# Attention and feed-forward sandwich on 8 cores: waits attached to matmuls, four value pieces moved to the last head pair, gates in quarters, slots normalized before masks

### What is the reference?

```python
x = x + layernorm(attn(layernorm(x)))          # x: (4, 4096, 1024), f32
x = x + layernorm(ffn(layernorm(x)))

def attn(t):                                   # 16 heads of 64, causal
    t = rmsnorm(t, norm_w)
    q, (k, v) = t @ Wq, split(t @ Wkv)
    p = softmax(causal(q @ k.T * 64 ** -0.5))
    out = sigmoid(t @ Wg)[..., None] * (p @ v) # one gate per token and head
    return out @ Wout

def ffn(t):                                    # int32 weights (3072 x 1024) / 127
    return (silu(t @ w_gate.T) * (t @ w_up.T)) @ w_down.T
```

### Which lines change?

Four things. In `project` and `weighted` the separate wait instructions of TensorE go, and the same semaphore is waited for in the first matmul of the piece or of the tile. The last four value pieces of the last pair, so far computed during the pair before it, are computed in batches 0 to 3 of the last pair itself, a whole piece in each; the pair before spreads 16 pieces over its 36 batches. The sigmoid's add and reciprocal run on a quarter of the gates in each of the first four batches, in place of all at once. VectorE normalizes a finished slot before it masks the tiles of the batch at hand.

```diff
+NLATE = 4
+def units_by_batch(n):
+    return [min(2 * n, -(-2 * n * (b + 1) // BATCHES_PER_GROUP))
+            for b in range(BATCHES_PER_GROUP)]
+UNITS_BY_BATCH = units_by_batch(NPIECE)
+UNITS_BEFORE_LAST = units_by_batch(NPIECE - NLATE)
...
     if g + 1 >= NG:
-        return []
-    u0 = UNITS_BY_BATCH[b - 1] if b else 0
-    return [(g + 1, u // 2, u % 2) for u in range(u0, UNITS_BY_BATCH[b])]
+        return [(g, NPIECE - NLATE + b, half) for half in range(2)] if b < NLATE else []
+    upto = UNITS_BEFORE_LAST if g + 2 == NG else UNITS_BY_BATCH
+    u0 = upto[b - 1] if b else 0
+    return [(g + 1, u // 2, u % 2) for u in range(u0, upto[b])]
...
             def project(g, n, half):
-                seq = NPIECE * g + n
+                evacuated = NPIECE * g + n - (1 if g == 0 else 0)
...
-                    if g == 0:
-                        if n >= 2:
-                            t.wait_ge(proj_ev, seq - 1)
-                    else:
-                        t.wait_ge(proj_ev, seq)
...
+                            if q == 0 and dc == 0 and evacuated > 0:
+                                i._wait_ge(proj_ev, evacuated)
...
+                        if dc == 0 and evacuated > 0:
+                            i._wait_ge(proj_ev, evacuated)
...
             def weighted(b):
                 if nb == 0 and g:
-                    t.wait_ge(proj_ev, NPIECE * (g + 1))
+                    t.wait_ge(proj_ev, NPIECE * (g + 1) - (NLATE if g == NG - 1 else 0))
...
-                    if i >= 2 * j:
-                        t.wait_ge(mask_ok, 2 * slot + (i - 2 * j) + 1)
-                    else:
-                        t.wait_ge(exp_ok, tile + 1)
+                    if i == 0 and g == NG - 1 and j >= NSB - NLATE:
+                        t.wait_ge(proj_ev, NPIECE * g + NKQ + j + 1)
...
+                                if kk == 0 and h == 0 and s == (1 if half else 0):
+                                    if i >= 2 * j:
+                                        m._wait_ge(mask_ok, 2 * slot + (i - 2 * j) + 1)
+                                    else:
+                                        m._wait_ge(exp_ok, tile + 1)
...
                         if unit == 0:
                             t.wait_ge(w_cv, WINDEX[("wo", DC - 1)] + 1)
+                            t.wait_ge(proj_ev, NPIECE * NG)
...
             def normalize_slot(g, j, chain):
+                if g == 0:
+                    v.wait_ge(gate_ok, j // 2 + 1)
...
             for b in range(NBATCH):
+                if slot_of(b - 2):
+                    chain = normalize_slot(*slot_of(b - 2), chain)
                 if slot_of(b):
                     apply_masks(b)
-                if b == 0:
-                    v.wait_ge(gate_exp, 1)
-                    v.tensor_scalar(gflat, gflat, 1.0, None, ALU.add).then_inc(dve_chain, 1)
+                if b < 4:
+                    some = gflat[:, 4 * H * b:4 * H * (b + 1)]
+                    if b == 0:
+                        v.wait_ge(gate_exp, 1)
+                    v.tensor_scalar(some, some, 1.0, None, ALU.add).then_inc(dve_chain, 1)
                     chain += 1
                     v.wait_ge(dve_chain, chain)
-                    v.reciprocal(gflat, gflat).then_inc(gate_ok, 1)
-                    v.wait_ge(gate_ok, 1)
-                if slot_of(b - 2):
-                    chain = normalize_slot(*slot_of(b - 2), chain)
+                    v.reciprocal(some, some).then_inc(gate_ok, 1)
```

More of the change, by code:

```diff
@@ L50 @@
 NKQ = 12
-UNITS_BY_BATCH = [min(2 * NPIECE, -(-2 * NPIECE * (b + 1) // BATCHES_PER_GROUP))
-                  for b in range(BATCHES_PER_GROUP)]
+NLATE = 4
[4 more added lines that the diff above has]
+UNITS_BEFORE_LAST = units_by_batch(NPIECE - NLATE)
 WUNITS = [("w", 0, k) for k in (1, 2, 0)] + [("wg",)]
```

### What did one profiled run look like?

How to read it: one execution, slowest core, us unless ns; L and a number is a source line. 1 busy time by engine, 2 the same in 40 slices (tenths; PEclk the granted TensorE clock), 3 DMA queues, 4 the chain that set the end, 5 groups by cost and what they waited for, 6 DMA issues and landing times.

```text
span 1254.1 us, 31324 instructions; the slowest of 8 cores (1247.5 to 1254.1 us)
## 1 busy us (share of the span) xinstructions
PE 1197.1 (95%) x12544; PEld 707.1 (56%) x12544; DVE 458.7 (37%) x909; ACT 672.6 (54%) x764; POOL 281.6 (22%) x392
## 2 busy tenths in 40 slices
PE   3899999999999999999989989999999999999997
PEld 2665766758667586675855544444444444444443
DVE  5963243332433324343247546412221221222122
ACT  5968888888888888888966621111211121112111
POOL 4352222222221223110025777300000000000001
PEclk9999999999999999999989999999999999999999
DMA  9964554545543454530032237631542154215401
GB/s 287 290 207 119 169 150 136 156 136 174 152 145 140 136 194 133 179 124 9 7 111 73 79 135 251 215 101 51 169 153 97 60 171 154 85 68 168 152 26 59
DMA packets 70813, 170.03 MB, mean 136 GB/s; under 512 B 24208, under 2 KB 24464, under 8 KB 70672
## 3 DMA queue, kind: packets, MB, share of 16 engines
q1 hardware_dynamic: 70672, 168.04, 41.8%
HBM read 136.55 MB, written 27.26 MB: 131 GB/s over the span
## 4 chain that ended last, share of the span: by engine, by line
PE 87%; DVE 5%; issue 2%; POOL 2%; DMA 2%; ACT 0%; DVEq 0%; SPq 0%; POOLq 0%; ACTq 0%
PE ps L807 26%; PE ps L624 13%; PE ps L829 12%; PE ps L706 11%; PE ps L674 11%; PE ps L614 9%; PE ps L716 3%; DMA xt<-x 2%; DVE bst_sb L911 1%; PE ps L792 1%; DVE bsr L1001 1%; POOL x L537 1%; DVE rg L989 1%; PE ps L726 0%; DVE on L993 0%
## 5 line engine op out<-in xcount | busy, mean ns | idle before, releaser
L870 ACT ACTIVATE pt<-ps 128x1024 bf16<-128x1024 f32 x576 | 529.5, 975 | 115.0 <-PE ps L674 104.8
L807 PE MATMUL ps<-x2t,gu 128*128 128x512 bf16 x1536 | 334.5, 379 | 0.4 <-DVE x2t L1021 0.4
L807 PEld LDWEIGHTS ps<-x2t,gu 128*128 128x128 bf16 x1536 | 149.7, 98 | 178.7 <-issue 0.5
L889 ACT ACTIVATE sil<-ps 128x512 bf16<-128x512 f32 x96 | 57.4, 598 | 296.3 <-PE ps L807 296.3
L706 PEld LDWEIGHTS ps<-vg,pt 128*128 128x128 bf16 x4352 | 168.6, 98 | 67.8 <-issue 36.9
L706 PE MATMUL ps<-vg,pt 128*128 128x65 bf16 x4352 | 185.8, 193 | 15.6 <-DVE on L993 11.5
L624 PE MATMUL ps<-xatt,wsl 128*128 128x512 bf16 x768 | 194.6, 383 | 3.2 <-DVE kt L937 1.5
L674 PE MATMUL ps<-qt,kt 64*128 64x256 bf16 (+1 forms) x2304 | 170.4, 267 | 1.7 <-ACT pt L870 1.7
L1085 DVE TENSOR_TENSOR hT<-sil,ps 128x512 bf16<-128x512 bf16 x96 | 66.0, 688 | 251.5 <-ACT sil L889 251.5
L829 PE MATMUL ps<-wd,hT 128*128 128x512 bf16 x720 | 156.1, 379 | 0.0
L614 PE MATMUL ps<-wsl,xatt 128*128 128x128 bf16 x2048 | 134.9, 219 | 3.1 <-DVE qt L939 3.1
(11 more groups left out here) (57 smaller groups left out, 648.8 us busy)
## 6 DMA issues: line engine op xcount, KB each, us to landing
gu<-gub SPq DMA_DIRECT2D x96, 512.0 KB, 3.3
xt<-x SPq DMA_DIRECT2D x32, 512.0 KB, 6.3
stage<-wqkv SPq DMA_DIRECT2D x24, 512.0 KB, 5.5
stage<-wgate SPq DMA_DIRECT2D x24, 512.0 KB, 6.5
stage<-wup SPq DMA_DIRECT2D x24, 512.0 KB, 6.7
gub<-wbf SPq DMA_DIRECT2D x48, 256.0 KB, 5.9
stage<-wdown SPq DMA_DIRECT2D x24, 512.0 KB, 5.7
rowbuf<-x SPq DMA_DIRECT2D x16, 512.0 KB, 4.2
```

What stands on the lines that cost most here:

```text
L807: m = t.matmul(ps[:, 2 * (n % 2) + w, :], gu[:, n % 4, w, dc, :], x2t[:, c, dc, :], start=(dc == 0), stop=(dc == DC - 1))
L870: a.activation(out=dst, in_=src, func=AF.Exp, scale=0.125)._wait_ge(qk_ok, tile + 1).then_inc(exp_ok, 1)
L889: a.activation(out=sil[:, n % 2, :], in_=ps[:, 2 * (n % 2), :], func=AF.Silu, scale=DEQ).then_inc(silu_ok, 1)
```

### How long did it take before?

| | before |
|---|---|
| median of 3 executions | 1258.49 us (1258.0 to 1311.9) |
| the profiled execution | 1255.86 us, span 1254.1 us on its slowest core |
| spans of the 8 cores | 1247.5 to 1254.1 us |
| TensorE matmul busy | 1197.1 us (95%) |
| ScalarE busy | 672.6 us (54%) |
| VectorE busy | 458.7 us (37%) |
| GpSimd busy | 281.6 us (22%) |
| chain that ended last | 87% TensorE, 5% VectorE, 2% DMA, 2% GpSimd |

### What did the forecast say?

The prediction took TensorE to bound the middle pairs narrowly; moved pieces -2 us, order and gates -5 us and waits -3 us sum to -10 us, giving 1249 us, range 1238 to 1259.

### Did it help?

Run time went down by 0.9%.

The changed kernel takes 1245.59 us (median of four runs, 1243.07 to 1246.13), before 1258.24 us beside it: a ratio of 0.991, 95% interval 0.9897 to 0.9923, that is 11 us less, inside the forecast range and near its 1249 us. Ratios, intervals and mean clocks leave out executions in which the cores of one die ran longer at a lower granted clock, as one of the four before did (1311.9 us).

A forecast was written before the change was run, and what follows sets the result against it.

The forecast's parts named there:

- TensorE sets the pace in the middle pairs: Middle pairs: TensorE bounds narrowly, 2.05 us for a batch with one half piece, against ScalarE's 1.95 us.
- A batch that loses its only half piece falls just to 1.95 us: Emptied batches of the pair before the last: four fall to 1.95 us, -0.4 us; moved pieces net -2 us.
- Filling batches 0 to 3 of the last pair costs 4.0 us and gives back at least 1.7 us of slow clock: Last pair, batches 0 to 3: whole pieces add 4.0 us; busy TensorE regains at least 1.7 us at output projection.
- The order of slots and masks takes a third of the 11.5 us of waits for normalized slots: Once in a pair, the new order saves, a third of 11.5 us in all; with a microsecond for gates, -5 us.
- Waits: 0.01 us for each of 288 batches, 3 us: All 288 batches: the removed wait instructions of TensorE save 0.01 us each, -3 us.
- The feared way to the slower side: Each of 576 tiles loses some 0.1 us of early weight load: about +55 us, 1310 us; over 2% slower 0.03.

### Why the sum came out right and three of its terms did not

The main cause of the measured 11 us (ratio 0.991, interval 0.9897 to 0.9923) is two things of like weight. The waits of the weighted sums, put into their first matmuls, alone make the kernel 5.4 us faster (0.994 to 0.9973), and the moved pieces alone 3.9 us (0.9958 to 0.998). VectorE's part alone (finished slots normalized before masks, gates by quarters) is worth 2.6 us (0.9967 to 0.9991), but in the idle start of the last pair, which the moved pieces fill, so it need not add to the rest. Pairs and steps count from 0 here; a step is the time from the first score of one batch to that of the next, pair 6 is the one that loses the pieces and pair 7 the last.

- **TensorE sets the pace in the middle pairs.** Right. Taking eight half pieces from pair 6 and changing nothing else shortened it from 76.00 to 71.48 us; in the whole change it takes 69.93, and the waits moved alone account for some 0.7 of this. The feed-forward stage took 519.5 us before and after, untouched as forecast.
- **"A batch that loses its only half piece falls just to 1.95 us", ScalarE's time for two tiles; so moved pieces bring a net 2 us.** Wrong in the bound: the pieces moved alone brought 3.9 us. The emptied batches fell from 1.91-2.02 to 1.05-1.16 us, and the batch after each gave 0.3 us or so of that back: two steps of 1.94 and 2.95 us became 1.05 and 2.30. ScalarE's 1.95 us is a bound on the mean of the batches, not on each one: in the kernel the scores have three pairs of banks, so TensorE can run ahead, and ScalarE's 72 tiles of a pair take 66 us of the 76 (528.8 us in eight pairs). Part of what the bound had left out was lost again: moved alone, the pieces made six steps in which a slot starts longer, one by 0.65 us and five by 0.14 to 0.20.
- **Filling batches 0 to 3 of the last pair costs 4.0 us and gives back at least 1.7 us of slow clock.** Right, and the clock gave back more: in the whole change 7.49 us became 11.64 (+4.15), and the two steps after them fell from 8.70 to 5.94 us (-2.76). That the clock, and not the moving, does this was shown by filling the same batches with 128 useless matmuls: the kernel then took 1.0013 of its time (1.0 to 1.0025), not the 4 us more that the filled batches alone would cost, and the first output projection took 1.90 us. Before, the granted clock had been 0.69 over 9 us behind a stretch in which TensorE was busy for 6.1 of 9 us; after the change it is 1.00. The Trainium skill, "TensorE: Matmul & The Clock Gate", section "What's actually happening", says that the throttled state is the default and that activity releases it; this trace agrees, with 3.60 us for eight matmuls behind the idle stretch and 1.90 us once it is filled.
- **The order of slots and masks takes a third of the 11.5 us of waits for normalized slots, in every pair, and the gates give 1 us, 5 us in all.** Wrong. With VectorE's part alone pairs 1 to 6 together took 460.7 us after 461.0, and the waits for slots fell from 9.4 to 8.7 us only (medians of the cores; 11.5 was the total of one core). A likely reason is that TensorE still works on a piece there while VectorE normalizes. The order counts only where TensorE has little between two slots: in the last pair while it is idle (a step of 3.00 us fell to 2.08, its wait from 1.65 to 0.72), and in pair 6 with fewer pieces, where the pieces moved alone brought a new wait of 0.55 us that the whole change does not have. In the last pair VectorE's part also spares most of the slow clock: from 625 to 650 us the clock was 0.86 to 0.93 on all eight cores before, and below 1.00 on two with VectorE's part alone; the cores' mean over the whole kernel rose from 0.9945 (23 executions) to 0.9964 (ten). The prediction had no such term for it. The gates moved a delay: in pair 0 the step that is third in time got 1.48 us shorter and the fifth 1.37 longer when order and gates were changed alone.
- **Waits: 0.01 us for each of 288 batches, 3 us.** Too small, and in the wrong places. In the middle of a slot a wait is free: such a batch takes 2.05 us with the separate waits, without them, and with those of the weighted sums doubled. A second separate wait at every tile of weighted sums made the kernel 10 us slower (1.0062 to 1.0099), by 0.09 to 0.11 us in just the eight batches of pair 6 in which a new slot's weighted sums start (one of them 0.19). There TensorE stands at the wait for the normalized slot, and the further waits are passed only behind it: from the end of the normalization to TensorE's next weight load it is 0.12 us with no separate wait behind, 0.23 with one and 0.33 with two. With both kinds of wait moved the kernel was 5.5 us faster, with the weighted sums' alone 5.4: the pieces' waits were worth little, about 0.1 us in pair 6.
- **The feared way to the slower side, a wait in the matmul that holds up its weight load at each of 576 tiles**, did not come: the first weighted sums of a batch in mid-slot start 0.90 us after its piece, as before.

The errors went opposite ways (order and gates 5 us forecast and 2.6 measured, waits 3 and 5.5, pieces 2 and 3.9). That the sum of 10 us came near the measured 11 was luck. The three parts alone make 3.9 + 5.5 + 2.6 = 12.0 us, and the interval of the whole is 9.7 to 13.0 us. What stays open: order and gates were only changed together, so that the 2.6 us are the order's is argued (they lie in the last pair, and the gates act in the first) and not shown; and the scatter of single steps in pairs 0 to 5, where GpSimd's conversions meet VectorE's work.

The gates show how such a delay is moved. VectorE in pair 0, before: the reciprocal of all gates stands ahead of a key piece (`kt`),

```profile
87.10 1.75 DVE L1034 RECIPROCAL gates_sb<-gates_sb 128x256 f32<-128x256 f32 x1
89.02 0.69 DVE L937 CAST kt<-ps 128x512 bf16<-128x512 f32 x1 [0.17 <-DVE gates_sb L1034]
```

and after, where that piece comes at 88.17, but a later quarter, behind the masks, stands ahead of the next:

```profile
88.17 0.69 DVE L949 CAST kt<-ps 128x512 bf16<-128x512 f32 x1 [0.63 <-PE ps L630]
...
92.64 1.03 DVE L1049 TENSOR_SCALAR gates_sb<-gates_sb 128x64 f32<-128x64 f32 x1
93.78 0.55 DVE L1052 RECIPROCAL gates_sb<-gates_sb 128x64 f32<-128x64 f32 x1
94.25 0.63 DVE L949 CAST kt<-ps 128x512 bf16<-128x512 f32 x1
```

### What carries over to other kernels?

In this kernel a separate wait cost TensorE something only behind another wait that was met late; look for the instructions that follow a late semaphore, put the second wait into the matmul there, and leave the rest alone. An engine whose mean need is 87% of a stage (66 us of 76) did not bound a single batch, as the buffers let the other run ahead, so take the stage's sum, not the batch's maximum. Work moved into an idle stretch of TensorE can be nearly free, as here, where the slow clock behind the stretch went with it.

### What did the runs show of the hardware?

- One more wait instruction, already met, costs TensorE 0.10 us behind a semaphore that it had to wait for (0.12, 0.23 and 0.33 us from VectorE's end to the weight load with none, one and two), and nothing in mid-slot (2.05 us a batch with and without). Taking the wait away shortened the batch by as much in four of the eight batches of pair 6 in which a slot starts, and by 0.03 to 0.06 us in the others.
- The slow stretch behind the same idle time differs from core to core: the step with the first output projection took 5.65 us on five cores before and 3.46 to 4.58 on three; with the stretch filled by useless matmuls, 2.77 or 2.78 on all eight, at a granted clock of 1.00.
- The quarter of the gates' add took 0.18 us at 88.78 and 94.79 and 1.03 us at 92.64, when GpSimd ran a 1.18 us conversion from 92.44 to 93.62. The Trainium skill, "SBUF — State Buffer", section "SBUF: two separate sides", says that GpSimd and some kinds of VectorE instruction (a two-port mode, or two inputs in SBUF) take turns at a shared pair of ports for whole instructions; the trace agrees in time, as the 1.03 us end 0.05 us after the conversion, but that this add is of such a kind is not shown.

GpSimd there:

```profile
92.44 1.18 POOL L520 CAST wout_sb<-stage 128x1024 bf16<-128x1024 f32 x1 [0.93 <-DMA stage<-wout]
```
